# The last residual of a small vision tower, added by TensorE in the projection's PSUM bank

## The edit

The third residual is formed in PSUM: `res2` enters bank 6 by a product with the identity, into columns 256 to 511, and the projection's products are added onto it. The turned form, which was two transposes of `res3`, is now made of products as well: for each half of the features `res2` times the identity, plus the projection with its operands exchanged (six products in all). VectorE reads the sum from PSUM for the moments and adds the output bias (GpSimd did this before); the tile `res3` is gone. In the softmax, the turn of the second half of the scores comes before `less_top(1)`, the fillers come behind that, both key sums come before both turns of `sz`, and the three fillers that stood between projection and transposes now stand behind the turned sum, ahead of two more that were there.

```diff
--- before.py
+++ after.py
@@ -53,7 +53,7 @@
 W2_SUM, Q2_CUT = 400, 6
 IN_HID = (0, 1, 2, 3, 6, 7, 4, 5)
 WARM_REL, WARM_TOP = 10, 2
-BANK_CTX, BANK_DEN, BANK_O1 = (6, 7), (0, 2), 5
+BANK_CTX, BANK_DEN, BANK_O1 = (6, 7), (0, 2), 6
 EXPAND = EXPERTS * RANK
 FA = EXPAND + EXPERTS
 FFN = D + FA
@@ -153,7 +153,7 @@
         ident, parity, mask8, causal = col("ident"), col("parity"), col("mask8"), col("causal")
 
 
-        res1, res2, res3 = [sb(f"res{n}", [P, D]) for n in range(1, 4)]
+        res1, res2 = [sb(f"res{n}", [P, D]) for n in range(1, 3)]
         centred = [sb(f"centred{n}", [P, D]) for n in range(2)]
         stats = sb("stats", [P, 4, 6])
         mv = sb("mv", [P, 4, 2])
@@ -284,6 +284,8 @@
         def conv(m):
 
             return bank(1 + m)[:, 0:TOK] if m < MH - 1 else bank(0)[:, D:D + TOK]
+
+        third = bank(BANK_O1)[:, D:2 * D]
 
         block = ctx.enter_context(nc.Block())
 
@@ -662,7 +664,7 @@
 
                 for i in range(NI):
                     for j in range(PAIRS):
-                        pe.matmul(strip(BANK_CTX[c], j, img(i)), pair_of(v3[:, i], c, j), ptf[0:G2, c, j, i, 0:L], start=(i == 0), stop=False,
+                        pe.matmul(strip(BANK_CTX[c], j, img(i)), pair_of(v3[:, i], c, j), ptf[0:G2, c, j, i, 0:L], start=(i == 0 and BANK_CTX[c] != BANK_O1), stop=False,
                                   skip_group_check=True)
 
             def weigh_distances(c):
@@ -678,30 +680,33 @@
             turn_scores()
             less_top(0)
             turn_top()
-            keep_clock(2, WARM_TOP)
-            less_top(1)
             pe.wait_ge(sem("shift_ready"), 1)
             turn("pt_full", 2, 1, sc)
-            sum_keys(0)
+            less_top(1)
+            keep_clock(BANK_O1, WARM_TOP)
+            pe.matmul(third[0:TOK], ident[0:TOK, 0:TOK], res2[0:TOK, :], start=False, stop=False, skip_group_check=True)
+            for c in range(KD):
+                sum_keys(c)
             pe.wait_ge(sem("constant_made"), MADE["rel_value"])
-            pe.wait_ge(sem("sz_ready"), 1)
-            turn("zt_full", 4, 0, sz)
-            sum_keys(1)
-            pe.wait_ge(sem("sz_ready"), 2)
-            turn("zt_full", 5, 1, sz)
+            for c in range(KD):
+                pe.wait_ge(sem("sz_ready"), c + 1)
+                turn("zt_full", 4 + c, c, sz)
             for c in range(KD):
                 weigh_keys(c)
                 weigh_distances(c)
             pe.wait_ge(sem("o1_in"), 16)
             for k in range(KD):
                 pe.wait_ge(sem("af1_ready"), k + 1)
-                last = pe.matmul(bank(BANK_O1)[0:TOK, 0:D], af[1][:, k, :], o1_sb[:, k, :], start=(k == 0), stop=(k == KD - 1))
+                last = pe.matmul(third[0:TOK], af[1][:, k, :], o1_sb[:, k, :], start=False, stop=(k == KD - 1), skip_group_check=True)
             last.then_inc(sem("o1_full"), 1)
+            for c in range(KD):
+                features = slice(c * P, (c + 1) * P)
+                turned = bank(3)[:, c * TOK:(c + 1) * TOK]
+                pe.matmul(turned, res2[0:TOK, features], ident[0:TOK, 0:TOK], start=(c == 0), stop=False, skip_group_check=True)
+                for k in range(KD):
+                    last = pe.matmul(turned, o1_sb[:, k, features], af[1][:, k, :], start=False, stop=(k == KD - 1), skip_group_check=True)
+            last.then_inc(sem("xt3_full"), 1)
             keep_clock(4, WARM_NORM - 1)
-
-
-            pe.wait_ge(sem("res3_ready"), 1)
-            columns("xt3_full", 3, res3, TOK, TOK)
             keep_clock(4, 2)
             pe.wait_ge(sem("xf3_ready"), 1)
 
@@ -718,6 +723,7 @@
             pe.transpose(bank(3)[:, 0:TOK], gate[0:TOK].rearrange("p e r -> p (e r)"), ident[0:TOK, 0:TOK]).then_inc(sem("gt_full"), 1)
             pe.wait_ge(sem("lorab_in"), 16)
             pe.wait_ge(sem("wf_ready"), 1)
+            pe.wait_ge(sem("res3_bias_ready"), 1)
             for c in range(KD):
                 pe.matmul(bank(6 + c)[0:TOK, 0:P], waxf[:, :], lorab_sb[:, c * P:(c + 1) * P], start=True, stop=True)\
                     .then_inc(sem("fb_full"), 1)
@@ -944,10 +950,6 @@
             pool.tensor_scalar(slot_less[0:ROWS, 0:ROWS], neg_ident[0:ROWS, 0:ROWS], slot_roots[0:ROWS, 0:1], 1.0, ALU.mult, ALU.mult)\
                 .then_inc(sem("slot_less_ready"), 1)
 
-            pool.wait_ge(sem("bias_in"), 16)
-            pool.wait_ge(sem("res3_ready"), 1)
-            pool.tensor_tensor(res3_bias[0:TOK, :], res3[0:TOK, :], bias_sb[0:TOK, 0:D], ALU.add).then_inc(sem("res3_bias_ready"), 1)
-
         @block.vector
         def _(dve):
             steps = [0]
@@ -1215,12 +1217,9 @@
                 dve.scalar_tensor_tensor(out=af[1][:, c, :], in0=rden1[:, c, :], scalar=1.0 / DEN_EPS, in1=bank(BANK_CTX[c])[:, 0:TOK],
                                          op0=ALU.min, op1=ALU.mult).then_inc(sem("af1_ready"), 1)
             dve.wait_ge(sem("o1_full"), 1)
-            dve.tensor_tensor(res3[0:TOK, :], bank(BANK_O1)[0:TOK, 0:D], res2[0:TOK, :], ALU.add).then_inc(sem("res3_ready"), 1)
-            dve.wait_ge(sem("res3_ready"), 1)
-
-
-            moments(3, res3)
+            moments(3, third)
             dve.wait_ge(sem("bias_in"), 16)
+            dve.tensor_tensor(res3_bias[0:TOK, :], third[0:TOK], bias_sb[0:TOK, 0:D], ALU.add).then_inc(sem("res3_bias_ready"), 1)
             dve.wait_ge(sem("router_full"), 1)
             dve.wait_ge(sem("rstd3_ready"), 1)
             link(dve.scalar_tensor_tensor(out=logit[0:TOK, :], in0=bank(0)[0:TOK, 0:EXPERTS], scalar=rstd[0:TOK, 3:4],
```

## The program it belongs to

```python
def _L1_attn_ref(x, w_q, w_k, w_v, w_o, rel_emb):
    ...                       # q, k, v by 16 heads of 16; q and k turned by position (rotary)
    scores = jnp.einsum('bhqd,bhkd->bhqk', q, k)
    ...
    scores = scores + jnp.einsum('bhqd,qkd->bhqk', q, rel)
    scores = jnp.where(causal[None, None], scores, NEG_INF)
    attn = jax.nn.softmax(scores, axis=-1)
    ctx = jnp.einsum('bhqk,bhkd->bhqd', attn, v)
    ctx = ctx + jnp.einsum('bhqk,qkd->bhqd', attn, rel)
    return ctx.transpose(0, 2, 1, 3).reshape(B, L, MODEL_DIM) @ w_o.T

def _L1_ffn_ref(x, base_w, base_b, lora_A, lora_B, router_w, router_b):
    result = jnp.einsum('bsd,od->bso', x, base_w) + base_b
    ax = jnp.einsum('bsd,edr->bser', x, lora_A)
    bax = jnp.einsum('bser,ero->bseo', ax, lora_B)
    logits = jnp.einsum('bsd,ed->bse', x, router_w) + router_b
    kth = jax.lax.top_k(logits, TOP_K)[0][..., -1:]
    expert_weights = jax.nn.softmax(jnp.where(logits < kth, NEG_INF, logits), axis=-1)
    return result + SCALING * jnp.einsum('bse,bseo->bso', expert_weights, bax)

h = _L0_tok_ref(x, ...)                                 # patches to 256 features, 36 tokens an image
h = h + _L0_attn_ref(_layernorm(h), ...)                # linear attention
h = h + _L0_ffn_ref(_layernorm(h), ...)                 # quantized, with a convolution
h = h + _L1_attn_ref(_layernorm(h, axis=-1), ...)       # the third residual: its sum is "res3" below
h = h + _L1_ffn_ref(_layernorm(h, axis=-1), ...)
return h
```

## The kernel as it stood

| | us |
|---|---|
| median of 3 runs (60.5 to 61.27) | 60.89 |
| the profiled execution, its own time | 61.19 |
| the profiled execution, span of the slowest core (7) | 59.5 |
| spans of the 8 cores | 58.1 to 59.5 |
| busy, of the span: TensorE products | 52.5 (88%) |
| busy: VectorE | 32.3 (54%) |
| busy: ScalarE | 22.9 (38%) |
| busy: GpSimd | 25.1 (42%) |

### One profiled run, no edit

How to read it: one execution, slowest core, us unless ns; L and a number is a source line. 1 busy time by engine, 2 the same in 40 slices (tenths; PEclk the granted TensorE clock), 3 DMA queues, 4 the chain that set the end, 5 groups by cost and what they waited for, 6 DMA issues and landing times.

```text
span 59.5 us, 1306 instructions; the slowest of 8 cores (58.1 to 59.5 us)
## 1 busy us (share of the span) xinstructions
PE 52.5 (88%) x474; PEld 31.5 (53%) x474; DVE 32.3 (54%) x117; ACT 22.9 (38%) x48; POOL 25.1 (42%) x66
## 2 busy tenths in 40 slices
PE   4999999999999799799796999987997999999520
PEld 1331455369656434679152579935644857638200
DVE  0000000746866497599949776695508959363850
ACT  0350000111959238888939530223810246225000
POOL 4998966709995599439970003500000000040000
PEclk9999999999999999999999999999999999999995
DMA  0698999899999988211000000014261400000001
GB/s 0 154 222 146 269 304 284 169 179 379 420 408 287 318 324 243 101 57 50 33 0 11 0 0 0 0 40 133 40 217 39 105 12 0 0 0 11 0 0 50
DMA packets 3529, 7.44 MB, mean 125 GB/s; under 512 B 395, under 2 KB 1473, under 8 KB 3522
## 3 DMA queue, kind: packets, MB, share of 16 engines
q1 hardware_dynamic: 3372, 7.14, 40.7%
q10 hardware_dynamic: 150, 0.21, 1.4%
HBM read 6.44 MB, written 0.91 MB: 124 GB/s over the span
## 4 chain that ended last, share of the span: by engine, by line
PE 64%; DVE 19%; DMA 5%; issue 4%; ACT 2%; DVEq 1%
PE psum L375 17%; PE psum L356 6%; DMA rel<-distance_scores 5%; PE psum L402 5%; PE psum L620 2%; PE psum L413 2%; PE psum L450 2%; PE psum L477 2%; DVE tap L1072 2%; PE psum L540 2%; PE psum L438 2%; PE psum L698 2%; PE psum L646 2%; PE psum L632 1%; PE psum L573 1%
## 5 line engine op out<-in xcount | busy, mean ns | idle before, releaser
L375 PE MATMUL psum<-const-float32-0.0 128*128 128x512 bf16 (+1 forms) x59 | 18.1, 429 | 0.8 <-PEq L1333 0.8
L375 PEld LDWEIGHTS psum<-const-float32-0.0 128*128 128x128 bf16 x59 | 6.1, 110 | 7.8 <-issue 4.3
L949 POOL TENSOR_TENSOR res_bias<-res,bias_sb 72x256 f32<-72x256 f32 x1 | 0.7, 718 | 14.4 <-DVE res L1218 14.4
L962 DVE BATCH_NORM_STATS2 stats<-psum 72x6 f32<-72x256 f32 x2 | 0.9, 428 | 10.5 <-PE psum L402 9.7
L738 ACT ACT_TABLE_LOAD x4 | 5.1, 1283 | 2.7 <-issue 2.7
L729 ACT ACTIVATE roots<-mv,eps_col 72x1 f32<-72x1 f32 x3 | 0.9, 292 | 8.8 <-DVE mv L963 8.8
L402 PE MATMUL psum<-tokw_sb,x_sb 128*72 128x256 f32 x12 | 3.1, 384 | 0.0
L930 POOL TENSOR_SCALAR w_sb<-w_sb,winv 128x1024 f32<-128x1024 f32 x2 | 2.2, 1118 | 1.9 <-DVE winv L998 1.8
L750 ACT ACTIVATE w_abs<-w_sb 128x1024 bf16<-128x1024 f32 x2 | 2.1, 1058 | 2.1 <-DMA w_sb<-in_w 2.0
L935 POOL COPY x<-xf_scaled 128x144 f32<-128x144 f32 x2 | 0.6, 306 | 5.4 <-DVE xf_scaled L1129 5.4
L925 POOL TENSOR_SCALAR w_sb<-w_sb,winv 128x1024 f32<-128x1024 f32 x2 | 2.2, 1118 | 1.4 <-DVE winv L998 1.4
(11 more groups left out here) (227 smaller groups left out, 119.4 us busy)
## 6 DMA issues: line engine op xcount, KB each, us to landing
w_sb<-in_w SPq DMA_DIRECT2D x4, 512.0 KB, 10.0
qkv_sb<-in_qkv_w SPq DMA_DIRECT2D x1, 768.0 KB, 12.9
tokw_sb<-in_tok_w SPq DMA_DIRECT2D x2, 256.0 KB, 5.4
qkv_sb<-in_qkv_w SPq DMA_DIRECT2D x1, 512.0 KB, 7.5
o_sb<-in_o_w SPq DMA_DIRECT2D x2, 256.0 KB, 12.9
ffn_sb<-in_ffn_w SPq DMA_DIRECT2D x1, 392.0 KB, 13.1
tokw_sb<-in_tok_w SPq DMA_DIRECT2D x2, 128.0 KB, 4.4
qkv_sb<-in_qkv_w SPq DMA_DIRECT2D x1, 256.0 KB, 7.7
```

The costliest lines, as they stand in the source:

```text
L375: pe.matmul(bank(b)[:, 0:width], zero.to_broadcast([P, P]), zero.to_broadcast([P, width]), start=not added, stop=True, skip_group_check=True)
```

## Timing with the edit

Change in run time: +2.4%.

| | before | after |
|---|---|---|
| median, us | 61.05 (60.5 to 61.27, 4 runs) | 62.45 (62.19 to 62.99, 4 runs) |
| ratio, 95% interval | | 1.0244 [1.0184, 1.0305] |
| the same kernels again, on another occasion | | 1.0213 [1.0149, 1.0277] |
| profiled execution: span of the slowest core, us | 59.5 (core 7) | 61.2 (core 4) |

The change made the kernel slower by 2.4%, 1.4 us; the interval is clear of no change, but not of a loss under 2%. All medians are of undisturbed executions, and where the profiled execution was itself a disturbed one, with spans of 122 and 168 us, only one interval on VectorE is read from it.

The account below looks back on a forecast made before the run. One end chain, from last softmax exponential to logits, bounds the kernel, with TensorE nearly full. +0.5 before the projection and +0.95 behind it sum to +1.45, taken as 1.4: 62.3 us, range 61.4 to 62.9.

Parts of the forecast that it names:

- the work behind the projection: Projection to router product: six float32 products (1.3) and five fillers (1.05) start the router product at 54.5 against 53.55, +0.95.
- a pass of 72 columns: Turned sum in columns: six float32 products are twelve passes, 0.12 each, 1.3 us in all.
- VectorE's saved addition: Before the moments: VectorE's addition no longer precedes them, but ScalarE takes the columns first, so no gain on the path.
- the chain behind the start of the router product: Tail from the router product on, logits included: claimed unchanged, adding nothing to the sum of +1.45.
- the part ahead of the projection: Softmax: work ahead of the `sz` turn starts the second exponential at 50.93 instead of 50.42, +0.5.
- The turn of `sz`: Softmax: residual product (0.44) and second key sum (0.26) come first, moving its start from 49.11 to near 49.8.
- two exponentials of 0.50: Softmax, after the `sz` turn ends at 50.35: two exponentials of 0.50 follow, the second from 50.93.
- The second key sum: Softmax: 0.26 of its 0.33 now comes ahead of the first turn of `sz`, delaying it.
- Where the key scores landed late: Softmax: TensorE then has time to spare, so the front term shrinks; total taken as 1.4 instead of 1.45.
- 1.45 by its terms: Whole tail: +0.5 before the projection and +0.95 behind it, sum +1.45, taken as 1.4.

## Afterwards

### Why the prediction was right, and where its steps missed

The main cause: TensorE takes its products in order, and the change put more of them ahead of the router product and ahead of the turns of the shifted scores (`sz`), whose exponentials the projection needs. Read from the first sum of the scores to the output store (medians of 8 cores), the kernel took 12.71 us before and 13.83 with the change. Of these 1.12 us, 0.77 arose behind the projection (six products and the fillers put 1.00 more in front of the router product, and the logits behind it made up 0.24), 0.43 came from the added residual product ahead of it, and the new order of the turns gave 0.08 back.

The forecast was 62.3 us, slower; measured were 62.45 against 61.05, a ratio of 1.0244 whose interval goes down to 1.0184, so a loss of over 2% is likely and not certain. Step by step:

- That the work behind the projection sets the loss: right. It was sized at +0.95 up to the start of the router product and was +1.00 (1.23 before, 2.23 after). With the three fillers taken out the stretch shrank by 0.48 and the time was 61.72; with the projection's four products left out of the turned sum it shrank by 0.89 and the time was 61.32; moving only the three fillers behind the transposes in the kernel before made it slower by 0.9% (61.54).
- That a pass of 72 columns (one of the two records of a float32 product) costs 0.12 and twelve of them 1.3: the two figures don't agree, as twelve of 0.12 are 1.44. The rows that it went by give 0.11 each, and 0.11 is what the 1.3 stands on. Measured were 0.89 for eight, 0.11 each, and 1.29 for all twelve (53.16 to 54.45 on core 4), so the term that went into the sum was right.
- That VectorE's saved addition is worth nothing: right by the trace, though no run tests it alone. The moments were done at 54.00 on core 4, and the copy of the columns, which ScalarE takes first, began at 54.65.
- That the chain behind the start of the router product is unchanged: missed, by 0.24. The logits started 0.64 behind the start of the router product before, 0.40 after. About 0.06 of it is the product itself, whose weights were loaded while the fillers ran (0.42 before, 0.36 after). The other 0.18 stands between the end of the product and the logits. The chain of waits of the kernel before, core 7, and of the changed kernel, core 4 (DVEq is VectorE's sequencer):

```profile
53.61 0.37 PE psum L711 x4
...
54.01 0.02 DVEq L1224
...
54.08 0.05 DVEq L1225
...
54.19 0.23 DVE logit L1226
```

```profile
54.61 1.09 PE psum L377 x5
55.70 0.22 PE psum L716 x4
55.92 0.03 issue
55.95 0.23 DVE logit L1225
```

  Before, the logits' instruction followed straight on the moments and had four semaphores to wait for (moments, bias loaded, router, root); two steps of their own, L1224 (the wait for the router product) and L1225 (that for the root), stand after the product has ended. Now the bias addition stands between and takes two of the four, and of the two steps one is left, for the root, at 55.39, which is 0.5 before the product ends. So the bias on VectorE, which the forecast did not price, gave something back. That the number of waits is the reason is supported by one interval only, not by a time: 0.22 when the four waits were put back into the changed kernel by adding the bias ahead of the moments, with both steps back behind the product, in one execution that took 169.66 us. Whether it is the number of waits, or which of them is left to the instruction itself (the moments' before, the router product's now), no run tells.
- That the part ahead of the projection costs 0.5, by way of the last exponential: somewhat too much, and not by that way alone. The projection ended 0.35 later in the median. On a core whose key scores landed early (core 7) it went from 7.54 to 7.98, +0.44, which is the residual's product to within 0.01. The turn of `sz` did come 0.69 later, as sized (0.70), but two exponentials of 0.50 queued back to back took 0.89, not 1.04, and the last one ended only 0.35 later. The projection's first half doesn't wait for that one: it needs the first half of the weighted distances, which came 0.47 later (5.69 before, 6.16 after, behind the first sum of the scores). The second key sum, 0.26 of the 0.70, delayed the turn and in the end not the projection: with the new order alone the turn came at 4.60 against 4.35 on core 7 before, and the projection ended at 7.55 against 7.54. Where the key scores landed late the loss was smaller, as the prediction had it: on core 5, where VectorE formed `sz` last of all, the stretch of the kernel before went up to 13.15 there, and that of the changed one was 13.83 or 13.84 on every core.
- The sum was thus 1.45 by its terms where the stretch shows 1.12 in the median, and 1.20 on the cores that were last before: too much by 0.15 ahead of the projection and by 0.24 behind the router product, too little by 0.05 between. The measured 1.4 is nearer to the forecast than the stretch is; the interval of the ratio, 1.1 to 1.9 us, holds both, so this nearness is partly luck.

A page of the Trainium skill agrees with what the queue shows: "TensorE: Matmul & The Clock Gate", section "Step-by-step: what each phase is for", says that weight loads may be pulled ahead of running products while the products themselves stay in program order. Here the router's weights were loaded at 55.33 and its product, behind five fillers, started at 55.54.

### What to carry to other kernels

Where TensorE is the engine that the chain runs through, an addition or transpose moved onto it must be paid by the pass: here one float32 product of 256 columns cost 0.43 us, and the six products of the turned sum held the queue for 1.3 us (53.16 to 54.45 on core 4), where an addition of 0.42 on VectorE and two transposes of 0.34 in all had stood. Filler products belong in a gap that exists; when the gap is filled with work, or moves, they go from free to on the path: three of them cost 0.48 us here, and with them taken out, two others being left, the granted clock stayed at 0.99 to 1.00 on every core. After moving a link, look again at which wait comes last at the next instruction, and at which half of a split product the next engine waits for.

### What was not expected of the hardware

- VectorE's instruction with four semaphores to wait for started 0.21 to 0.22 us behind the end of the product that it needed (four kernels), with two semaphores 0.04 to 0.06 behind it (three kernels). In the kernel before the root came last, 0.04 behind the product; in the same kernel with only its three fillers moved behind the transposes it had been there for 0.47, and the 0.21 was the same.
- ScalarE's exponentials of 72x400 took 0.50 each alone, and 0.89 for two (the weighted distances' ones, in the changed kernel) where the second didn't have to wait for its turned scores. The Trainium skill's page "ScalarE: Activation LUTs", section "What ACT_TABLE_LOAD costs", gives an overlap of about 93 ns for activations back to back; the trace has 0.10 to 0.11, which agrees.
- A float32 product of 256 columns shows as two records, 0.22 from start to start, the same as a bf16 one of 512 columns. "FP8 and Floating Point Precision" of the Trainium skill, section "TensorE Precision Notes", speaks of four passes for float32; by that and the pace of the bf16 filler an estimate for 256 columns is 0.43, and 0.43 is what the residual's product cost. At 72 columns a float32 product took 0.22, two records of 0.11, which is half as much and not the 72/256 that its columns would make of it (0.12); why is open.
